# A graph layer and an expert layer on one core: expert pages laid out in two phases, and a second accumulation bank for one of the dense products

## The chip, the core and the metric

The kernel runs on one core of a Trainium2 chip. The metric is the device time of one execution in microseconds (us); lower is better. The core has a matrix engine (PE in the profile), a vector engine (DVE), a scalar engine (ACT), GpSimd (POOL) and SyncE (SP). Each works through its own instructions in order and waits on semaphores. SP issues plain transfers, POOL issues indirect ones (gathers and scatters by a list of row numbers); both kinds run on the same 16 DMA engines. PE writes into eight accumulation banks of 128 x 512 floats.

## What is computed

There are 10000 rows of 512 values (padded to 10112 = 79 tiles of 128), 5000 edges and 8 experts.

```
x = x + gnn(layernorm(x)):
    support = xn @ w1;  trans = xn @ w2 + b2;  gate = sigmoid(xn @ w3 + b3)
    agg[src] += support[dst] * edge_weight          (5000 edges)
    out = relu(agg + b1);  result = trans + gate * (out - trans)
x = x + ffn(layernorm(x)):
    logits = xn @ Wg;  the two best of 8 experts per row, softmax of their logits
    y = sum over these two e of share_e * ((silu(xn @ W[e]) * (xn @ V[e])) @ W2[e])
```

Every row goes through exactly two experts. The pair (a, b) of a row is its class; there are 28 classes. The kernel sorts the rows by class into pages of 128 rows, so that a page needs the weights of two experts only. With 28 classes there can be up to 106 pages (the constant `PAGES`); the last ones may be empty, and they are run all the same.

## The kernel before

It has three stages, and PE's work in each is written out in a fixed order.

**Edges.** The first 15 tiles go through the gate and trans products alone. Then 40 edge tiles (k = 0 to 39) are interleaved with 20 more tiles: per k, PE forms edge sums, a message product and one gate or trans product. POOL gathers edge rows, and for each k issues `add_edges(k)` (L599): an indirect transfer that adds the 128 messages to rows of `agg` in memory. It waits for the landing of the add before it (`added`), because two adds may hit one row. After it, POOL computes `edge_rstd(k + 4)`, without which DVE can't normalise edge tile k + 4. SP loads tiles and edge lists ahead; at k = 2 it also writes blanks into the table `slots` (L482).

**Turns.** The remaining 44 tiles (t = 35 to 78) take one turn each (`TURNS` = 44). A turn runs the gate product and the trans product of tile t (12 matmuls of 512 columns each) and, beside them, for one or two earlier tiles: the mix with `agg`, the second layer norm, a transpose, the router's logits, and, for each group of 4 tiles, the class of every row (`classes`), the count of rows per class (`count_members`, POOL L688), the rank of every row in its class (`ranks`) and the place where its entry goes (`slots_of`). `put_slots` (POOL L700) scatters the entries (row number, scale, two shares) of 4 tiles into `slots`, one indirect transfer per tile. All of it is staggered: what a tile's group needs last comes 4 turns after its mix, so that the loop has 5 more turns without a product (`LAST_TURN` = TURNS + 5). The trans product waits until DVE has taken the trans product before it out of the one bank they share (`trans_sb`, L1039). Then comes the layout, once for all pages: count the pages of each class, give each page a number, gather their entries (`page_meta`, POOL L725), transpose them into `row_of` and `tables`.

**Pages.** For each of 106 pages: POOL gathers its 128 rows (`load_page`, L736, 8 pages ahead), PE transposes them (L1381), ACT and DVE split them into a high and a low part, PE multiplies with the two experts (L1534, L1536), DVE and ACT form the hidden values, PE transposes (L1544) and multiplies back (L1552), ACT copies the result out of its bank (`experts_copy`, L937), and POOL adds it to the output rows in memory (L748). The result buffer `page_out` has three slots: ACT's copy for page s waits for the landing of the store of page s - 3. POOL's order in this loop is load of page s + 8, wait for the copy of page s, store of page s. PE's order in iteration s is transpose of page s + 2, hidden products of page s + 1, transpose of the hidden values of page s, back product of page s - 1.

## Time and profile before

| | us |
|---|---|
| median of 3 runs | 1235.16 (1233.57 to 1235.39) |
| the profiled execution's own time | 1238.37 |
| its span | 1236.6 |
| PE busy | 1118.9 (90%) |
| DVE busy | 908.2 (73%) |
| POOL busy | 902.1 (73%) |
| ACT busy | 618.3 (50%) |

A row of the timeline gives the start in us from the span's start, the duration, the engine, the line, the operation with what it writes and reads, how many were merged, and in brackets how long the engine was idle just before and what ended that. Waits give a sum, how often and the longest. The edge stage ends near 410 us, the turns near 812 us, and the first page's rows reach PE near 862 us.

### The profile page before, as it was taken

How to read it: one execution, taken by the hardware profiler on the slowest of the kernel's cores; microseconds unless marked ns; L12 is line 12 of the kernel's file. 1: busy time of each engine (PE TensorE's matmuls, PEld its weight loads, DVE VectorE, ACT ScalarE, POOL GpSimd, SP SyncE). 2: the span in 40 equal slices, each digit the busy share in tenths (PEclk: the TensorE clock that was granted, in tenths of full speed). 3: DMA queues.
4: the chain of work that ended last, by engine and by line, in shares of the span. 5: the costliest groups of instructions: out<-in, count | busy, mean ns of one | idle time of the engine just before them, and what ended most of it. 6: DMA issues, size and time to landing. Idle time of an engine off the chain costs nothing. (4 is left out here: it accounts for less than half of the span.)

```text
span 1236.6 us, 23609 instructions
## 1 busy us (share of the span) xinstructions
PE 1118.9 (90%) x6486; PEld 963.2 (78%) x6486; DVE 908.2 (73%) x2165; ACT 618.3 (50%) x1539; POOL 902.1 (73%) x1007
## 2 busy tenths in 40 slices
PE   4898989999999799989799999972999999999997
PEld 2687877777878588777687877761999999999996
DVE  6557588887886488878988888862677777777775
ACT  2333333333333265567465656550566666666664
POOL 1767377767775558878888889885588888788885
PEclk9899989999999898989999999965899999999999
DMA  8999866676675766867566766721477778787620
GB/s 298 333 376 364 288 154 155 168 167 146 162 173 116 256 220 214 225 202 217 191 216 190 239 194 194 227 69 38 96 137 137 132 138 142 137 142 137 100 32 1
DMA packets 115323, 220.27 MB, mean 178 GB/s; under 512 B 21322, under 2 KB 26442, under 8 KB 115200
## 3 DMA queue, kind: packets, MB, share of 16 engines
q1 hardware_dynamic: 79520, 155.95, 38.6%
q0 software_dynamic: 35680, 62.81, 28.8%
q8 instruction: 61, 1.00, 0.3%
q14 instruction: 62, 0.51, 0.1%
HBM read 129.79 MB, written 103.05 MB: 188 GB/s over the span
## 5 line engine op out<-in xcount | busy, mean ns | idle before, releaser
L1376 PE MATMUL bank<-w_hi,xT_hi 128*128 128x512 f32 x624 | 262.4, 421 | 34.0 <-DVE gate_in L1029 17.3
L1376 PE MATMUL bank<-w_hi,xT_lo 128*128 128x512 f32 x624 | 252.6, 405 | 0.0
L1376 PE MATMUL bank<-w_lo,xT_hi 128*128 128x512 f32 x624 | 251.2, 403 | 0.0
L1534 PE MATMUL bank<-wV_parts,pageT_hi 128*128 x848 | 212.8, 341 | 1.8 <-DVE pageT_lo L958 1.8
L748 POOL DMA_INDIRECT out_rows<-page_out,row_of x106 | 169.9, 1603 | 53.4 <-issue 35.6
L1536 PE MATMUL bank<-wV_parts,pageT_lo 128*128 x848 | 189.7, 224 | 0.0
L1376 PEld LDWEIGHTS bank<-w_hi,xT_hi 128*128 128x128 f32 x624 | 122.7, 197 | 63.1 <-DVE gate_in L1029 19.4
L1536 PEld LDWEIGHTS bank<-wV_parts,pageT_lo 128*128 128x128 f32 x848 | 164.3, 194 | 0.0
L1534 PEld LDWEIGHTS bank<-wV_parts,pageT_hi 128*128 128x128 f32 x848 | 161.6, 191 | 2.3 <-issue 2.2
L736 POOL DMA_INDIRECT page_x<-out_rows,row_of x106 | 120.6, 1137 | 40.7 <-issue 30.6
L1376 PEld LDWEIGHTS bank<-w_hi,xT_lo 128*128 128x128 f32 x624 | 121.9, 195 | 27.9
L1376 PEld LDWEIGHTS bank<-w_lo,xT_hi 128*128 128x128 f32 x624 | 122.9, 197 | 24.6 <-issue 0.8
L599 POOL DMA_INDIRECT agg<-messages_out,target x40 | 65.7, 1642 | 89.9 <-DVE target L1137 52.2
L958 DVE TENSOR_TENSOR xT_lo<-xT_in,xT_hi 128x512 fp32r<-128x512 f32 x79 | 78.7, 997 | 54.1 <-ACT xT_hi L778 53.7
L793 ACT ACTIVATE base_gate<-gate_in 128x512 f32<-128x512 f32 x79 | 49.7, 629 | 114.6 <-DVE gate_in L1029 114.6
L700 POOL DMA_INDIRECT slots<-meta,slot_i x79 | 85.6, 1084 | 26.0 <-issue 19.0
L1336 DVE TENSOR_TENSOR z<-bank,z_low 128x256 f32<-128x256 f32 x106 | 45.0, 425 | 76.8 <-ACT z_low L918 76.8
L553 POOL TENSOR_TENSOR a_rs<-a_ve,minus_half 128x1 f32<-128x1 f32 x79 | 50.2, 635 | 70.1 <-ACT a_ve L784 57.7
L1552 PE MATMUL bank<-wO_hi,hT 128*128 x212 | 92.0, 434 | 0.1
L1456 PEld LDWEIGHTS bank<-wg_c,x1T 128*128 128x128 f32 x632 | 80.0, 199 | 12.9 <-ACT x1T L869 10.3
L1552 PE MATMUL bank<-wO_lo,hT 128*128 x212 | 83.5, 394 | 0.0
L1456 PE MATMUL bank<-wg_c,x1T 128*128 128x8 f32 x632 | 78.2, 258 | 4.9 <-ACT x1T L869 4.9
(189 smaller groups left out, 2788.8 us busy)
## 6 DMA issues: line engine op xcount, KB each, us to landing
agg<-b_all SPq DMA_DIRECT2D x20, 1024.0 KB, 5.6
xT_in<-in_xT SPq DMA_DIRECT2D x79, 256.0 KB, 3.9
x_in<-in_x SPq DMA_DIRECT2D x79, 256.0 KB, 3.1
agg_in<-agg SPq DMA_DIRECT2D x79, 256.0 KB, 4.5
out_rows<-x SPq DMA_DIRECT2D x79, 256.0 KB, 4.7
lead_rows<-base_gate SPq DMA_DIRECT2D x35, 512.0 KB, 3.9
lead_in<-lead_rows SPq DMA_DIRECT2D x35, 512.0 KB, 5.7
slots<-page_meta SPq DMA_DIRECT2D x1, 4480.0 KB, 24.3
```

Of the source, the lines that this page charges most:

```text
L553: nc.gpsimd.tensor_tensor(a_rs[t % 2][:, :], a_ve[t % 2][:, :], minus_half[:, 0:1], ALU.pow).then_inc(a_rstd, 1)
L599: pool.indirect_dma_start(out=agg, out_offset=bass.IndirectOffsetOnAxis(ap=target[:, k:k + 1], axis=0), in_=edge_msg[k % EDGE_SLOTS], in_o ...
L700: pool.indirect_dma_start(out=slots, out_offset=bass.IndirectOffsetOnAxis(ap=slot_i[:, q, j:j + 1], axis=0), in_=meta[:, q, j, :], in_offs ...
L736: pool.indirect_dma_start(out=page_x[s % PAGE_RING][:, :], out_offset=None, in_=out, in_offset=bass.IndirectOffsetOnAxis(ap=row_of[:, s:s ...
L748: pool.indirect_dma_start(out=out, out_offset=bass.IndirectOffsetOnAxis(ap=row_of[:, s:s + 1], axis=0), in_=page_out[s % 3][:, :], in_offs ...
L793: nc.scalar.activation(base_gate[t % 4][:, 1, :], gate_in[t % 2][:, :], ACT.Sigmoid).then_inc(gate_rdy, 1)
L958: nc.vector.tensor_tensor(out, whole, f32(high), ALU.subtract).then_inc(done, 1)
L1376: last = nc.tensor.matmul(ps, a[:, c, :], b[:, c, :], start=n == 0, stop=n == len(terms) - 1)
L1456: last = nc.tensor.matmul(p_lg[b % 2][:, 0:NE], x1T[b % 2][:, c, :], wg_c[:, c, :], start=c == 0, stop=c == C - 1)
L1534: nc.tensor.matmul(out_hi_lo, hi[:, c, :], weights[:, bass.ds(pair[e] * 2 * P, 2 * P)], start=c == 0, stop=False)
L1536: done = nc.tensor.matmul(out_hi_lo[:, 0:P], lo[:, c, :], weights[:, bass.ds(pair[e] * 2 * P, P)], start=False, stop=c == C - 1)
L1552: done = nc.tensor.matmul(p_y[s % 2][:, :], hT[s % 2][:, e, :], wOp[b][:, bass.ds(pair[e], 1), :].rearrange("p a d -> p (a d)"), start=n = ...
```

## The change

Three things are changed.

1. **Two phases of pages.** After the first 14 groups (56 tiles) every class has a known number of full pages; at least 28 of them exist whatever the data (`EARLY`). These 28 are laid out during turns 37 to 43, in steps that hang on the ends of turns, and their first 6 row gathers are issued in turn 43. The page loop starts with them. The last groups (17, 18 and 19) are counted, ranked and scattered inside the first iterations of the page loop, the layout of the other 78 pages follows in iterations 8 to 17. Empty turns 45 to 48 are gone.
2. **Banks.** The trans products of odd tiles go to a second bank, so that one waits for the DVE pass two tiles back. The hidden transposes and the back product of the page loop have one bank each in place of two, and the logits of a turn share one.
3. **Copies.** The gathers of the early pages are issued before the last rows of `out` are stored. SP copies the input rows of the 23 late tiles (9 and 14 tiles) from `x` to `out`, in two transfers in the edge stage (k = 8 and 12).

The same arithmetic is done for every row. The diff, cut to its core:

```diff
-EARLY_PAGES = 7
+EARLY_RING = 6
 PAGE_RING = 10
 GROUP = 4
+READY = 14
...
+    EARLY = (READY * GROUP * P - NCLS * (P - 1)) // P
+    LAID = [EARLY, PAGES - EARLY]
...
-        p_x1T, p_lg, p_rank, p_mean = bank[2:4], bank[4:6], bank[6], bank[7]
+        p_x1T, p_lg, p_rank, p_mean = bank[6:8], bank[5], bank[4], bank[3]
-        p_class, p_meta = bank[6], bank[7]
-        p_pageT, p_z, p_hT, p_y = bank[0:2], bank[2:4], bank[4:6], bank[6:8]
+        p_class = (bank[3], bank[7])
+        p_pageT, p_z, p_hT, p_y = bank[2:4], bank[0:2], bank[5], bank[6]
...
+        def p_trans_of(t):
+
+            return bank[2] if t >= LEADS and t % 2 == 1 else p_trans
...
+        COUNT_IN = closes[READY - 1] + 5
+        FIRST_IN, WHERE_IN, GATHER_IN, FIELDS_IN, LOAD_PAGES_IN = [COUNT_IN + n for n in (1, 2, 3, 5, 6)]
...
+        COUNT_AT = 8
+        FIRST_AT, WHERE_AT, GATHER_AT, FIELDS_AT = [COUNT_AT + n for n in (2, 4, 5, 9)]
...
+        MEMBERS_AT, BEST_AT = {TURNS - 1: 0, TURNS: 4}, 2
+        RANKS_AT = {TURNS - 3: 0, TURNS - 2: 1, TURNS - 1: 3, TURNS: 6}
+
+        def done_at(at, s):
+            return [g for i in sorted(at) if at[i] == s for g in closed_in(i)]
...
+                if k in (8, 12):
+
+                    late = sorted(u for u in order[READY * GROUP:] if (u < LEADS) == (k == 8))
+                    rows = slice(late[0] * P, (late[-1] + 1) * P)
+                    sp.dma_start(out[rows, :], x[rows, :]).then_inc(blanked, 16)
...
+            def gather_meta(h):
+
+                groups = READY if h == 0 else GROUPS
+                for q in range(2):
+                    pool.wait_ge(meta_st[q], 16 * sum(size(g) for g in range(q, groups, 2)))
+                pool.wait_ge(blank_rdy, 4 + 2 * h)
+                pool.wait_ge(page_rdy, h + 1)
+                pool.indirect_dma_start(
+                    out=page_meta[0:LAID[h], :], out_offset=None, in_=slot_pages,
+                    in_offset=bass.IndirectOffsetOnAxis(ap=phases[h]["page_i"][:, 0:1], axis=0),
+                    bounds_check=NCLS * CAP_PAGES - 1, oob_is_err=False,
+                ).then_inc(page_meta_ld, 16)
...
+                if EARLY_RING <= s < PAGE_RING:
+                    pool.wait_ge(trans_ps, TILES)
...
+                if i == GATHER_IN:
+                    gather_meta(0)
+                if i == LOAD_PAGES_IN:
+                    for s in range(EARLY_RING):
+                        load_page(s)
...
                 ).then_inc(out_st[s % 3], 16)
+                for g in done_at(RANKS_AT, s):
+                    put_slots(g)
+                if s == 1:
+                    for g in closed_in(TURNS):
+                        b_rstd_of(g)
+                for g in done_at(MEMBERS_AT, s):
+                    count_members(g)
+                if s == GATHER_AT:
+                    gather_meta(1)
 
...
+            def fields(h):
+                n = LAID[h]
+                act_e.wait_ge(row_rdy, h + 1)
+                nc.scalar.activation(phases[h]["tables"][:, :, :], p_class[h][:, META_AT:META_AT + META * n].rearrange(
+                    "p (f s) -> p f s", f=META), ACT.Copy).then_inc(tables_rdy, 1)
...
+                if i == COUNT_IN:
+                    pages_of_classes(0)
+                if i == FIRST_IN:
+                    pages_in_order(0)
+                if i == WHERE_IN:
+                    pages_found(0)
+                if i == FIELDS_IN:
+                    rows_found(0)
+                    blank_meta()
+                    blank_rows(5)
...
-                after(pe, trans_sb, t)
-                product(p_trans[:, :], xTp[t % 2], w2p).then_inc(trans_ps, 1)
+                after(pe, trans_sb, t - 1 if t >= LEADS else t)
+                product(p_trans_of(t)[:, :], xTp[t % 2], w2p).then_inc(trans_ps, 1)
...
+            def find_fields(h):
+                n = LAID[h]
+                pe.wait_ge(page_meta_ld, 16 * (h + 1))
+                by_field = page_meta[0:n, :].rearrange("p (s f) -> p s f", f=META)
+                for f in range(META):
+                    done = nc.tensor.transpose(p_class[h][:, META_AT + f * n:META_AT + (f + 1) * n], by_field[:, :, f],
+                                               ident[0:n, 0:n])
+                done.then_inc(meta_ps, 1)
...
-                after(pe, hT_lo, s - 1)
+                after(pe, hT_lo, s)
...
-                after(pe, out_rdy, s - 1)
+                after(pe, out_rdy, s)
...
+            for b in mixed_in(TURNS):
+                x1_transpose(b)
+                if s == 0:
+                    logits(TURNS)
+                    pe.wait_ge(lg_sb, TILES)
+                    pe.wait_ge(x1T_sb, TILES)
                 h_transpose(s)
                 if s > 0:
                     experts_out(s - 1, pairs.pop(s - 1))
+                for g in done_at(RANKS_AT, s):
+                    ranks(g)
+                if s == COUNT_AT:
+                    count_classes(1)
+                if s == FIRST_AT:
+                    first_pages(1)
+                if s == WHERE_AT:
+                    find_pages(1)
+                if s == FIELDS_AT:
+                    find_fields(1)
```

POOL's program at the passage from turns to pages, before (L700 puts entries, L674 to L678 form scales, L688 counts, L725 gathers the entries of all pages, L736 loads a page, L748 stores one):

```order
L700 DMA slots<-meta,slot_i 286720x4 x4
L674 TENSOR_SCALAR meta<-b_ssq 128x3
L676 COPY meta<-ids 128x3
L678 TENSOR_TENSOR meta<-meta,minus_half 128x3
L688 TENSOR_TENSOR earlier_of<-earlier_of,member 128x28 x7
L700 DMA slots<-meta,slot_i 286720x4 x7
L725 DMA page_meta<-slots,page_i 106x512
L736 DMA page_x<-out_rows,row_of 128x512 x9
L748 DMA out_rows<-page_out,row_of 10112x512
```

And in the changed kernel, from the last sum of the turns on (L616 is that sum, L772 loads a page, L707 are the last two mixes, L805 stores a page, L742 puts entries, L730 counts):

```order
L616 TENSOR_TENSOR base_gate<-trans,x_in 128x512
L772 DMA page_x<-out_rows,row_of 128x512 x6
L707 TENSOR_TENSOR x_2<-x_2,base_gate 128x512
L707 TENSOR_TENSOR x_3<-x_3,base_gate 128x512
L714 TENSOR_SCALAR meta<-b_ssq 128x4
L716 COPY meta<-ids 128x4
L718 TENSOR_TENSOR meta<-meta,minus_half 128x4
L772 DMA page_x<-out_rows,row_of 128x512 x3
L805 DMA out_rows<-page_out,row_of 10112x512
L742 DMA slots<-meta,slot_i 286720x4 x4
L730 TENSOR_TENSOR earlier_of<-earlier_of,member 128x28 x4
L772 DMA page_x<-out_rows,row_of 128x512
```

The 11 puts and 7 counts of the last three groups, which stood ahead of all loads and stores, now stand between the stores of pages 0 to 6; the gather of the entries of the other 78 pages stands after the store of page 13.

SP's queue in the edge stage, before (L437 loads an edge list, L421 and L417 a tile, L444 stores one):

```order
L437 DMA src_row<-in_src_rows 128x128 x2
L421 DMA xT_in<-in_xT 128x512
L417 DMA x_in<-in_x 128x512
L444 DMA lead_rows<-base_gate 128x1024
L437 DMA src_row<-in_src_rows 128x128 x2
```

And the same stretch in the changed kernel (L525 is the new copy):

```order
L473 DMA src_row<-in_src_rows 128x128
L525 DMA out_rows<-in_x 48x12288
L473 DMA src_row<-in_src_rows 128x128
L457 DMA xT_in<-in_xT 128x512
L453 DMA x_in<-in_x 128x512
L480 DMA lead_rows<-base_gate 128x1024
```

The copy of 9 tiles stands between two edge lists, in 48 pieces; that of 14 tiles, in 64 pieces, stands in the same way four edge tiles later.

## Rows read from the trace of the kernel before

**Rows 1.** Engines by stretch: length, busy us of PE, PEld, DVE, ACT, POOL, clock, DMA.
```profile
550.00:600.00 50.00, 44.51 (x241) 37.57 (x240) 42.77 (x93) 31.11 (x84) 44.01 (x47) 0.95 0.72 213
...
825.00:850.00 25.00, 9.57 (x43) 7.98 (x43) 9.24 (x52) 3.90 (x17) 16.31 (x23) 0.50 0.04 12
...
900.00:1000.00 100.00, 100.00 (x767) 93.43 (x765) 74.08 (x178) 63.30 (x149) 82.10 (x59) 1.00 0.78 136
```

**Rows 2.** Timeline between the last product of the turns and the first pages.
```profile
811.79 0.40 PE L1376 MATMUL bank<-w_hi,xT_lo 128*128 128x512 f32 x1
...
817.83 2.93 POOL L688 TENSOR_TENSOR earlier_of<-earlier_of,member 128x28 fp32r<-128x28 f32 x4
...
821.34 3.58 PE L1456 MATMUL bank<-wg_c,x1T 128*128 128x8 f32 x16 [2.31 <-ACT x1T L869]
...
821.94 2.48 POOL L667 TENSOR_TENSOR x<-x,base_gate 128x512 f32<-128x512 f32 x2
...
847.86 1.67 POOL L725 DMA_INDIRECT page_meta<-slots,page_i  x1 [2.19 <-issue]
855.81 0.98 PE L1512 MATMUL bank<-ident,page_meta 106*128 106x106 f32 x4 [12.39 <-DMA page_meta<-slots,page_i]
...
858.04 1.06 POOL L736 DMA_INDIRECT page_x<-out_rows,row_of  x1 [8.51 <-DVE row_of L1322]
...
860.70 1.00 POOL L736 DMA_INDIRECT page_x<-out_rows,row_of  x1 [0.30 <-issue]
...
869.41 1.08 PE L1381 MATMUL bank<-ident,page_x 128*128 128x128 f32 x4
```

**Rows 3.** Timeline, one iteration in the middle of the page loop.
```profile
1039.87 0.60 PE L1381 MATMUL bank<-ident,page_x 128*128 128x128 f32 x4
...
1041.00 0.59 ACT L937 ACTIVATE page_out<-bank 128x512 f32<-128x512 f32 x1
1041.06 1.18 POOL L736 DMA_INDIRECT page_x<-out_rows,row_of  x1 [0.31 <-issue]
...
1042.55 1.61 POOL L748 DMA_INDIRECT out_rows<-page_out,row_of  x1 [0.30 <-issue]
...
1043.27 0.60 PE L1381 MATMUL bank<-ident,page_x 128*128 128x128 f32 x4
```

**Rows 4.** DMA issues over the whole program: count, median us to landing.
```profile
out_rows<-page_out,row_of POOLq DMA_INDIRECT x106, 4.9
```

**Rows 5.** Timeline, POOL's routing work of the last groups.
```profile
832.93 0.20 POOL L674 TENSOR_SCALAR meta<-b_ssq 128x3 f32<-128x3 f32 x1 [1.25 <-DMA slots<-meta,slot_i]
...
834.22 1.19 POOL L688 TENSOR_TENSOR earlier_of<-earlier_of,member 128x28 fp32r<-128x28 f32 x4
...
838.38 0.96 POOL L700 DMA_INDIRECT slots<-meta,slot_i  x1 [0.30 <-issue]
```

**Rows 6.** Timeline, POOL's edge adds 1, 2, 3 and 33.
```profile
142.98 1.59 POOL L599 DMA_INDIRECT agg<-messages_out,target  x1 [9.29 <-ACT messages_out L822]
...
153.23 1.57 POOL L599 DMA_INDIRECT agg<-messages_out,target  x1 [6.83 <-DMA agg<-messages_out,target]
...
160.27 1.69 POOL L599 DMA_INDIRECT agg<-messages_out,target  x1 [0.30 <-issue]
...
369.26 1.68 POOL L599 DMA_INDIRECT agg<-messages_out,target  x1 [0.30 <-issue]
```

**Rows 7.** DMA from 120 to 150 us: GB/s in 40 slices, issues.
```profile
GB/s 377 218 265 374 255 156 206 296 386 416 401 406 406 415 412 377 382 401 407 404 385 314 218 235 270 358 352 369 374 338 223 247 337 350 305 290 227 275 292 94
...
slots<-page_meta SPq DMA_DIRECT2D x1, 4480.0 KB, 24.3
...
agg<-messages_out,target POOLq DMA_INDIRECT x2, 10.6
```

**Rows 8.** The same from 180 to 230 us.
```profile
agg<-messages_out,target POOLq DMA_INDIRECT x7, 5.8
```

**Rows 9.** Waits from 450 to 800 us: sum, times, longest.
```profile
PE bank L1376 <- DVE trans L1039: 13.1, 9, 3.6
```

More of the change, by code:

```diff
@@ L1476, in _, with count_classes, first_pages, find_pages @@
             pe.wait_ge(rounded, 2)
-            for i in range(LAST_TURN):
+            def count_classes(h):
+                if h == 0:
+                    counts, tiles = earlier_of[:, READY % 3, 0, :], READY * GROUP
+                else:
+                    last = GROUPS - 1
+                    full = size(last) == GROUP
+                    counts = earlier_of[:, (last + 1) % 3, 0, :] if full else earlier_of[:, last % 3, size(last), :]
+                    tiles = TILES
+                pe.wait_ge(counted, tiles)
+                nc.tensor.matmul(p_class[h][0:NCLS, 0:1], f32(counts), f32(ones[:, 0:1]), start=True,
+                                 stop=True).then_inc(class_ps, 1)
+            def first_pages(h):
+                pe.wait_ge(class_step, (3, 16)[h])
+                nc.tensor.matmul(p_class[h][0:NCLS, 1:2], behind[0:NCLS, 0:NCLS], phases[h]["class_pages"][:, :],
+                                 start=True, stop=True).then_inc(class_ps, 1)
+            def find_pages(h):
+                v, n = phases[h], LAID[h]
+                pe.wait_ge(class_step, (9, 22)[h])
+                nc.tensor.matmul(p_class[h][0:n, 2:3], v["page_row"][:, :], f32(ones[0:NCLS, 0:1]), start=True, stop=True)
+                for e in range(2):
+                    done = nc.tensor.matmul(p_class[h][0:1, EXPERT_AT[e]:EXPERT_AT[e] + n], class_cols[:, 1 + e:2 + e],
+                                            v["in_class"][:, :], start=True, stop=True)
+                done.then_inc(page_ps, 1)
+            def find_fields(h):
+                n = LAID[h]
+                pe.wait_ge(page_meta_ld, 16 * (h + 1))
[4 more added lines that the diff above has]
+                done.then_inc(meta_ps, 1)
+            for i in range(TURNS + 1):
                 t = LEADS + i
@@ L1486, in _ @@
                     trans_product(t)
-                for b in mixed_in(i - 1):
-                    logits(b)
+                logits(i - 1)
                 if i in MEAN_IN:
@@ L1564, in _ @@
             hidden_products(0, pairs[0])
+            for b in mixed_in(TURNS):
+                x1_transpose(b)
             for s in range(PAGES):
```

364 lines of the change are left out of this document (218 added, 146 removed).

## The prediction

> **What bounds the kernel now.** I read the engines by stretch first, then the timeline where PE is idle, then one iteration of the page loop, then the waits. In the page loop PE is busy for all of 100 us at full clock [rows 1]; in the turns for 44.5 of 50 us at a clock of 0.95 [rows 1]; between them, from 825 to 850 us, for 9.6 of 25 us at 0.50, the lower of its two levels (1.2 of 2.4 GHz) [rows 1]. The last product of the turns ends at 812.2 and page iteration 0 begins at 869.4 [rows 2]. These 57 us are what the two phases can take away from. They hold POOL's end of the routing, a gather of the entries (847.86, PE goes on at 855.81, 7.95 us later) and the first page loads (858.04) [rows 2].
>
> The page loop is where the routing goes, so the question is who has room there. An iteration takes 1043.27 - 1039.87 = 3.40 us [rows 3]. POOL's rows fill it: load 1.18, gap 0.31, store 1.61, gap 0.30, together 3.40 [rows 3]. Some of this hides a wait: ACT's copy ends at 1041.59 and the store's row begins 0.96 later, and a load with nothing in its way takes 1.00 and 0.30 [rows 2, 3]. So POOL by itself needs 3.21 to 3.40 us per page. It has at most 0.19 us to spare for each, although the page calls it 73% busy. What POOL is given in the loop makes it late, and it hardly catches up.
>
> How late may it be? A store begins 2.68 us after the start of iteration s + 2 (1042.55 - 1039.87) [rows 3] and lands 4.9 us later [rows 4], at 7.6. The copy that reuses its buffer begins three iterations later at 10.2 + 1.13 = 11.3 [rows 3]. That is 3.7 us of room. The single bank of the back product leaves a little more: the copy ends 1.7 us into the iteration, and the back product that waits for it is the last piece of PE's 3.4 us (0.7 us, an estimate). After about 4.4 us PE pays for everything.
>
> **The change, part by part.** The sum is made against the profiled execution's own 1238.4 us; the median of the runs is 3.2 us lower, and I carry the difference over.
>
> *Start of the pages.* POOL is the one to follow. Its count of group 17 ends at 820.8 [rows 2]. The new gather in turn 40 adds 1.67 + 0.30 = 2.0 us in front, as POOL has hardly a gap in the turns (44.0 of 50 us busy, gaps of 0.3 not counted) [rows 1, 2]: 822.8. The last sum takes 1.2 (to the next row at 821.94): 824.0. Six loads of 1.30 [rows 2] end at 831.8, two mixes of 1.24 [rows 2] at 834.3. PE transposes these two tiles and starts iteration 0 at about 836. The other way: first load to iteration 0 was 869.41 - 858.04 = 11.4 us [rows 2], and 824.3 + 11.4 = 835.7. So the loop starts 33.4 us earlier.
>
> *The first 18 iterations.* Before, iteration 18 begins at 1039.87 - 32 x 3.40 = 931.2 (1039.87 is iteration 50) [rows 3]. Now POOL sets it. Store 0 comes 13.2 us after the loop's start: two iterations 6.8; half clock at first 0.5 (869.41: transposes of 1.08 in place of 0.60 [rows 2, 3]); logits of the last two tiles 1.8, half of the 3.58 at half clock [rows 2], and 1.4 for ACT's copies and a rank product, an estimate; 2.7 to the store. From there to the second gather POOL has in its row 14 stores of 1.91 (26.7), 13 loads of 1.30 (16.9), 11 puts of 0.96 + 0.30 (14.0) [rows 5], two counts, 1.19 and 2.93 for four tiles [rows 2, 5], say 3.2 together, and one scale group 1.3 (832.93 to 834.22) [rows 5]: 62.1, and 0.3 for the gap. The gather starts at 75.6. PE's transposes of the entries stand at the end of iteration 17 and wait for it: 7.95 for the gather, 1.1 for themselves [rows 2], 84.7 after the start, at 920.7. Behind this wait on PE are all products of page 17 and later, and DVE and ACT stand with it. PE would have been there at about 836 + 61 + 7 for its own added work (the 3.2 above, the other ranks, the layout products, 0.98 for the last [rows 2]) = 904, so of 33.4 us won it loses 23. Iteration 18 begins 10.5 us earlier than before. Waits of this size were followed by half clock at 825 to 850 [rows 1]; I take 1.5 us off. This term: 9.0 us won. Both ends: with counts at 2.93 each, POOL at 3.40 per page and the gather's landing as slow as the adds beside other traffic (10.6) [rows 7], about 1 us; with none of POOL's lateness reaching PE, 26.
>
> *Copies.* 23 tiles of 256 KB are 6.03 MB, moved in the edge stage. There the period is (369.26 - 160.27) / 30 = 6.97 us per edge tile [rows 6], and POOL's chain of adds sets it: an add waits for the landing of the one before, 5.8 us [rows 8], and frees the scale that edge tile k + 4 needs. The trace has a transfer like it: the blanks, 4480 KB on the same queue, landed in 24.3 us, and adds beside them in 10.6 in place of 5.8 [rows 7, 8]. The add after it came 10.25 us later (142.98 to 153.23) [rows 6], 3.3 more than the period. The lower end is one such add, 3.3 us, for both copies. The upper is the whole DMA time of the copies at the highest rate seen, 416 GB/s [rows 7]: 14.5 us. I take the middle, 9.0 lost. By the Trainium skill (DMA: Bandwidth & Descriptors, section on queues, rings and completion order) a DMA engine changes between queues only after a packet of several descriptors. By it each engine would work off its three or four large pieces before the rows of an add, and the copies would cost their full time; the adds' 10.6 beside the blanks agree in direction.
>
> *Turns.* PE waited 13.1 us, nine times, for DVE's pass over the trans bank [rows 9]. The second bank takes that wait away, but the next gate product waits for DVE too (its pass over the gate bank and the low part of the next tile), and DVE, 42.8 of 50 us busy [rows 1], is late for that as well. What is late next is the gate pass. Ends: 0 and 13.1 won; I take 5. Against it stand four small layout steps at the ends of turns 37, 38, 39 and 42. DVE waits for PE in each before its trans pass, and POOL's sum and the next mixes queue behind it. Ends: nothing, if DVE has that time, and 4 x 3.6 = 14 us, PE's longest wait for DVE in that stretch [rows 9]; I take 2, near the low end, since DVE has until the next turn to make up for it. Net 3 won. The single banks for hidden transposes and back product cost nothing while POOL is on time.
>
> Sum: 1238.4 - 9.0 + 9.0 - 3.0 = 1235.4, less 3.2: **1232 us**. With its terms' ends this case alone spans 1223 to 1242.
>
> **Rivals.**
>
> *A. The rings absorb POOL's work.* Then PE pays only its own 7 us: 1238.4 - 26.4 + 9 - 3 - 3.2 = 1215. For it: PE stands still at times, and POOL uses that time. Against: 3.7 us of room for 18.5 us of work.
>
> *B. The copies cost more than the pages win (slower).* Adds 0 to 2 took 23 us beside the blanks where 14 is normal: 9 us for two adds. If the two copies meet four adds, 18 us: 1238.4 - 9 + 18 - 3 - 3.2 = 1241. It decides above 14.5 us. Place: edge tiles 8 to 16. For it: POOL waits for a landing in each period. Against: at 416 GB/s both are over in 14.5 us, two adds' time.
>
> *C. The first phase is late.* DVE's waits at the ends of turns 37 to 42 push the mixes, POOL gets to its six loads 8 us later: 1240.
>
> *D. The second bank gives back its whole 13.1 us*, 8.1 more than taken above: 1224. For it: nine waits have that one name. Against: DVE is 86% busy in the turns [rows 1].
>
> **How the numbers follow.** The main case has 0.37, A 0.15, B 0.25, C 0.12, D 0.11. Within 0.2% (2.5 us, about what a measurement of this kernel can tell from no change) lies a part of the main case, with a bit of C. Faster: A, D and 0.18 of the main case, 0.44. Slower: B, most of C and 0.06 of the main case, 0.40. Same: 0.16. Range: 1214 to 1246.
>
> **What would show it.** The start of the page loop near 836 and iteration 18 near 921; POOL without a gap from store 0 to the second gather; PE waiting for ACT's copies or for counts in iterations 3 to 10 and some us for the entries in iteration 17; add landings near 10 us at edge tiles 8 to 16 and a stage longer by 9; the wait for the trans pass gone, that for the gate pass grown. I am wrong if PE has no idle time in iterations 0 to 17, or if the edge stage keeps its length.

## The result, and the profile after

The changed kernel takes 1269.34 us (median of 4 runs, 1265.83 to 1272.76); the kernel before, on the same chip, 1235.28 us (1233.57 to 1236.03). The ratio is 1.0281, with a 95% interval of 1.0259 to 1.0303. So the change costs 34 us. The prediction was 1232, in a range of 1214 to 1246.

I cut both profiled executions at the same four events. First the kernel before, from its timeline (start us, length, engine, line, operation): the last edge add, the last pass over a transform, and the page transposes that open iteration 18. Iteration 0 begins at 869.41 [rows 2], the span is 1236.6.

```profile
406.81 1.60 POOL L599 DMA_INDIRECT agg<-messages_out,target  x1 [1.68 <-issue]
...
816.58 0.74 DVE L1039 SCALAR_TENSOR_TENSOR trans<-bank,a_rs,b_all 128x512 f32<-128x512 f32 x1
...
931.18 0.60 PE L1381 MATMUL bank<-ident,page_x 128*128 128x128 f32 x4
```

The same events in the changed kernel, with the beginning of iteration 0 (848.89):

```profile
420.63 1.62 POOL L639 DMA_INDIRECT agg<-messages_out,target  x1 [1.59 <-issue]
...
832.41 0.75 DVE L1128 SCALAR_TENSOR_TENSOR trans<-bank,a_rs,b_all 128x512 f32<-128x512 f32 x1
...
848.89 1.06 PE L1543 MATMUL bank<-ident,page_x 128*128 128x128 f32 x4
...
935.77 0.60 PE L1543 MATMUL bank<-ident,page_x 128*128 128x128 f32 x4
```

The span after is 1267.4 us.

| stretch | before | after | difference |
|---|---|---|---|
| start to last edge add | 406.8 | 420.6 | +13.8 |
| to the last transform pass | 409.8 | 411.8 | +2.0 |
| to page iteration 0 | 52.8 | 16.5 | -36.3 |
| iterations 0 to 17 | 61.8 | 86.9 | +25.1 |
| iteration 18 to the end | 305.4 | 331.6 | +26.2 |

The sum is +30.8, the difference of the two spans. The seam between turns and pages shrinks, and most of what it gives is lost again in iterations 0 to 17, both as forecast. Two rows stand out: the edge stage, and the 88 iterations behind the second layout, where I had expected nothing.

**Edge stage.** POOL's adds in the changed kernel; in brackets the idle time ahead and what ended it. Behind each copy one add comes late, 14.43 and 18.30 us after the one before it, where 7 is the rule.

```profile
171.31 1.69 POOL L639 DMA_INDIRECT agg<-messages_out,target  x1 [0.30 <-issue]
...
185.74 1.57 POOL L639 DMA_INDIRECT agg<-messages_out,target  x1 [10.90 <-DMA agg<-messages_out,target]
...
206.31 1.60 POOL L639 DMA_INDIRECT agg<-messages_out,target  x1 [0.30 <-issue]
...
224.61 1.58 POOL L639 DMA_INDIRECT agg<-messages_out,target  x1 [14.85 <-DMA agg<-messages_out,target]
```

The two copies among the DMA issues of the same kernel (KB, us to landing):

```profile
out_rows<-in_x SPq DMA_DIRECT2D x1, 3584.0 KB, 17.4
...
out_rows<-in_x SPq DMA_DIRECT2D x1, 2304.0 KB, 11.5
```

**Iterations 0 to 17.** The engines over these iterations, in the kernel before and then in the changed one (length, busy us of PE, PEld, DVE, ACT, POOL, clock, DMA):

```profile
869.40:931.20 61.80, 61.80 (x467) 57.95 (x467) 45.12 (x109) 38.09 (x90) 42.64 (x32) 0.98 0.63 112
...
848.90:935.80 86.90, 74.71 (x505) 68.87 (x505) 52.30 (x154) 42.33 (x105) 56.71 (x54) 0.85 0.53 97
```

Of the 25.1 us that they lose, PE is idle for 12.2. It is also busy for 12.9 us more, and not all of that is added work: it works 18.9 us at a granted clock of 0.50, before 3.0. That is about 8.0 us lost to the clock (an estimate: half of the difference), and leaves 4.9 for the added work.

**Pages.** The engines by stretch show PE no longer full in the page loop, in 900 to 1000 us as against the 100.00 busy us of before [rows 1]; from 1210 us on, where the page loads have ended, it is full again:

```profile
900.00:1000.00 100.00, 97.79 (x732) 88.93 (x732) 71.87 (x180) 59.88 (x140) 76.62 (x59) 1.00 0.74 133
...
1210.00:1240.00 30.00, 29.91 (x231) 27.89 (x230) 21.62 (x52) 18.98 (x44) 21.55 (x17) 1.00 0.12 12
```

From page 30 to page 95 the pages take 3.71 us each, by the starts of ACT's copies (3.40 before), and at some of them PE stands idle just ahead of the hidden transposes (L1733) with "issue" as the cause: it waits for nothing that another engine signals. The idle time shown is less than what the pages lose, as the ends of matmuls are modelled and cover part of a gap. What stands ahead of L1733 in PE's queue is the reading of the two experts of a page out of a table into registers (L1712, in the kernel before L1523). These reads are the place. Changed kernel first, all reads, those of 940 to 960 and those of 940 to 1200 us (columns: count, ns shortest/median/longest, first and last start):

```profile
L1712 PEldq TENSOR_LOAD <-pair_i x212: 298/304/979, 840.7 to 1248.4; - x106
...
L1712 PEldq TENSOR_LOAD <-pair_i x12: 300/303/304, 940.1 to 957.5; - x12
...
L1712 PEldq TENSOR_LOAD <-pair_i x142: 298/305/979, 940.1 to 1199.2; - x142
```

And the kernel before:

```profile
L1523 PEldq TENSOR_LOAD <-pair_i x212: 297/302/486, 863.0 to 1220.8; - x106
...
L1523 PEldq TENSOR_LOAD <-pair_i x153: 297/302/420, 941.6 to 1199.8; - x153
```

Before, a read takes 0.30 us and two of 212 take more than 0.35. After, 75 of 212 do, up to 0.98. They are not there at once: from 940 to 960 us all twelve are short and a page takes 3.39; POOL is then still late and has only its 0.30 us between rows. From about 970 us on POOL idles ahead of its stores, is on time, and the long reads begin. Here is such a case, from the timeline of the changed kernel:

```profile
1041.24 1.58 POOL L805 DMA_INDIRECT out_rows<-page_out,row_of  x1 [1.39 <-issue]
1042.21 0.60 PE L1543 MATMUL bank<-ident,page_x 128*128 128x128 f32 x4
1043.12 1.15 POOL L772 DMA_INDIRECT page_x<-out_rows,row_of  x1 [0.31 <-issue]
1043.34 0.59 ACT L1009 ACTIVATE page_out<-bank 128x512 f32<-128x512 f32 x1
1044.94 0.41 PE L1733 MATMUL bank<-ident,h 128*128 128x128 f32 x2 [0.34 <-issue]
```

The reads of this stretch, one by one:

```profile
L1712 PEldq TENSOR_LOAD <-pair_i x1: 301/301/301, 1042.9 to 1042.9; - x1
L1712 PEldq TENSOR_LOAD <-pair_i x1: 979/979/979, 1043.5 to 1043.5; - x1
L1712 PEldq TENSOR_LOAD <-pair_i x1: 851/851/851, 1046.9 to 1046.9; - x1
L1712 PEldq TENSOR_LOAD <-pair_i x1: 303/303/303, 1048.1 to 1048.1; - x1
```

And the DMA in it, in two stretches (the last two columns: share of the DMA engines, GB/s):

```profile
1042.80:1043.30 0.50, 0.50 (x8) 0.50 (x6) 0.50 (x2) 0.45 (x1) 0.19 (x2) 1.00 0.00 0
1043.30:1043.70 0.40, 0.40 (x6) 0.40 (x5) 0.28 (x2) 0.40 (x2) 0.40 (x1) 1.00 1.40 92
```

POOL's store ends at 1042.82, and about 0.5 us later its row packets set in: 0 GB/s until 1043.30, 92 from there. The second read begins at 1043.5, in that moment, and ends at 1044.49. The hidden transposes follow 0.45 us later; PE had nothing left to do. I call this time, from the end of a page's second read to its hidden transposes, the lead of PE's queue. PE's queue has little to make up for it with: from the end of this read to the next one at 1046.9 are 2.4 us, and two reads with the step between them take 0.95, together 3.35 of a page's 3.38 to 3.40. Every long read goes straight into the period, and lead once lost is won back by some hundredths of a us per page only.

The kernel before, in the iteration of [rows 3]: its reads begin at 1040.1 and 1040.8, and the store's packets set in 0.2 us after the second has ended (108 GB/s from 1041.25). The transposes come at 1042.11, 1.05 us behind the second read.

```profile
L1523 PEldq TENSOR_LOAD <-pair_i x1: 299/299/299, 1040.1 to 1040.1; - x1
L1523 PEldq TENSOR_LOAD <-pair_i x1: 303/303/303, 1040.8 to 1040.8; - x1
```

Its DMA by stretch:

```profile
1040.75:1041.25 0.50, 0.50 (x7) 0.50 (x6) 0.50 (x2) 0.50 (x2) 0.19 (x2) 1.00 0.10 33
1041.25:1041.65 0.40, 0.40 (x7) 0.40 (x5) 0.37 (x2) 0.34 (x1) 0.40 (x1) 1.00 1.53 108
```

The same order of events shows over all reads of the changed kernel. Of 64 that begin at most 0.2 us behind the end of a store's row on POOL (or before that end) none takes over 0.35 us, of 102 that begin 0.2 to 1.4 us behind it 72 do, of 36 that begin later 2 (ten more come before the first store). In the kernel before, only 6 of its reads begin in that stretch.

### The profile page after: what moved, and what is told of

Same layout as the page of the kernel before. It is cut to its first block, busy times and chain, and to the rows that moved or that the text cites. A ratio compares the mean times of both kernels' runs of the same rounds, so it can differ in the third digit from the quotient of the medians.

```text
span 1267.4 us, 23595 instructions
## 1 busy us (share of the span) xinstructions
PE 1142.6 (90%) x6500; PEld 976.0 (77%) x6500; DVE 905.4 (71%) x2175; ACT 618.4 (49%) x1505; POOL 896.9 (71%) x1008
## 4 chain that ended last, share of the span: by engine, by line
PE 34%; POOL 27%; DMA 14%; issue 12%; DVE 7%; ACT 5%; SPq 1%; POOLq 1%; ACTq 0%; DVEq 0%
PE bank L1723 10%; PE bank L1741 7%; DMA agg<-messages_out,target 7%; POOL slots L742 6%; PE bank L1538 5%; DMA edge_x<-in_x,dst_i 4%; POOL x L707 4%; PE bank L1725 4%; PE bank L1543 4%; POOL base_gate L616 4%; PE bank L1733 3%; POOL agg L639 2%; POOL keep L621 2%; POOL base_gate L626 2%; ACT deviations L922 2%
## 5 line engine op out<-in xcount | busy, mean ns | idle before, releaser
L805 POOL DMA_INDIRECT out_rows<-page_out,row_of x106 | 167.4, 1579 | 89.9 <-ACT page_out L1009 55.1
L1723 PE MATMUL bank<-wV_parts,pageT_hi 128*128 x848 | 215.4, 344 | 1.9 <-DVE pageT_lo L1047 1.9
L1725 PEld LDWEIGHTS bank<-wV_parts,pageT_lo 128*128 128x128 f32 x848 | 167.0, 197 | 0.0
L1723 PEld LDWEIGHTS bank<-wV_parts,pageT_hi 128*128 128x128 f32 x848 | 164.4, 194 | 2.3 <-issue 2.3
L772 POOL DMA_INDIRECT page_x<-out_rows,row_of x106 | 113.6, 1072 | 32.5 <-issue 30.9
L1047 DVE TENSOR_TENSOR xT_lo<-xT_in,xT_hi 128x512 fp32r<-128x512 f32 x79 | 72.1, 912 | 58.5 <-ACT xT_hi L844 58.0
L742 POOL DMA_INDIRECT slots<-meta,slot_i x79 | 86.5, 1095 | 23.2 <-issue 20.2
L983 ACT ACTIVATE pageT_hi<-bank 128x512 fp32r<-128x512 f32 x106 | 63.3, 597 | 75.2 <-PE bank L1543 75.0
L1620 PEld LDWEIGHTS bank<-wg_c,x1T 128*128 128x128 f32 x632 | 77.8, 195 | 13.8 <-ACT x1T L935 11.6
L922 ACT ACTIVATE deviations<-x 128x512 f32<-128x512 f32 x79 | 49.8, 630 | 72.1 <-POOL x L707 69.0
```

What stands on the lines that cost most here:

```text
L742: pool.indirect_dma_start(out=slots, out_offset=bass.IndirectOffsetOnAxis(ap=slot_i[:, q, j:j + 1], axis=0), in_=meta[:, q, j, :], in_offs ...
L772: pool.indirect_dma_start(out=page_x[s % PAGE_RING][:, :], out_offset=None, in_=out, in_offset=bass.IndirectOffsetOnAxis(ap=phases[h]["row ...
L805: pool.indirect_dma_start(out=out, out_offset=bass.IndirectOffsetOnAxis(ap=phases[h]["row_of"][:, n:n + 1], axis=0), in_=page_out[s % 3][: ...
L922: nc.scalar.activation(deviations[:, :], x1[b % X1_RING][:, :], ACT.Copy, accum_out=b_sum[:, b % 2:b % 2 + 1]).then_inc(b_summed, 1)
L983: nc.scalar.activation(pageT[s % 2][0][:, :, :], chunked(p_pageT[s % 2]), ACT.Copy).then_inc(pageT_hi, 1)
L1047: nc.vector.tensor_tensor(out, whole, f32(high), ALU.subtract).then_inc(done, 1)
```

## The experiments

All times are medians of three rounds and a profiled run (4 to 7 runs); the kernel before was timed beside each group at 1234.1 to 1236.0 us.

**First group: what lengthens the pages, and what the copies cost.**

e1 gives the back product a second bank again, from page 11 on; e2 does the same for the hidden transposes.

```diff
+        def p_y_of(s):
+            return bank[4] if s >= 11 and s % 2 == 1 else p_y
...
-                after(pe, out_rdy, s)
+                after(pe, out_rdy, s if s <= 11 else s - 1)
```

> The changed kernel, with a second PSUM bank for the back product from page 11 on (bank 4, free by then); nothing else. After the change the pages 30 to 95 take 3.71 us each in place of 3.40, and PE's queue is held by the reads of the expert pair: in 75 of 212 reads over 0.35 us, up to 0.98, in place of 0.30. Theory 1 (lost lead): with one bank the PE queue waits in front of the back product until ACT has emptied the bank, so it dispatches with less lead, its reads of the pair fall into the time in which POOL issues a page load, are stretched there, and PE stands still. Then this kernel's pages return to 3.40 us, no read is longer than 0.5, and the time is 1269 - 0.31 x 80 = about 1244. Theory 2 (POOL's phase alone): the reads collide because POOL is no longer late; the bank has nothing to do with it: 1269, period 3.7, reads as long as before. Theory 3 (bank of the hidden transposes): 1269.

Measured: 1267.43 us (1264.38 to 1270.32), period of pages 30 to 95 3.72, reads up to 1.01 us. Theory 1 falls.

> The changed kernel, with a second bank for the hidden transposes from page 11 on, and still one for the back product. Theory 1 (lost lead through the back product's bank): no change, 1266 to 1271, period 3.7. Theory 2 (POOL's phase alone): no change either. Theory 3 (bank of the hidden transposes): period 3.40, about 1244.

Measured: 1268.29 us (1266.53 to 1274.13), period 3.73. Theory 3 falls. The single banks cost nothing that these runs can tell.

e3 takes the reads away.

```diff
-                        pairs[s + 2] = pair_of(s + 2)
+                        pairs[s + 2] = pairs[0] if s % 2 == 0 else pairs[1]
```

> The changed kernel without the pair reads in the page loop: PE's queue keeps the experts of pages 0 and 1 for all pages (this leaves out the choice of the experts; same matmuls, same banks). Theories 1 and 2 both say the stretched reads are what holds PE: period 3.40 or less (bounded by PE's 3.38 or POOL's 3.24 to 3.40), 1269 - 26 = about 1243 or a little below. Theory 3, or a direct wait of PE for ACT's copy out of the single bank: period stays 3.7, 1269.

Measured: 1241.54 us (1241.28 to 1243.94). PE is full again in its page loop, at 3.39 us per page:

```profile
1000.00:1100.00 100.00, 100.00 (x770) 93.58 (x769) 74.01 (x177) 63.26 (x148) 77.97 (x60) 1.00 0.72 126
```

The reads are what the pages lose their time by. The time falls by 27.8 us, all that the pages had lost. As this run takes whole reads away, 0.95 us of the queue per page, it does not yet tell that their stretching is what hurts; e9 below keeps them.

e4 moves the copies out of the edge stage into the turns, one tile in each.

```diff
-                if k in (8, 12):
...
-                    sp.dma_start(out[rows, :], x[rows, :]).then_inc(blanked, 16)
...
+                if i < TILES - READY * GROUP:
+                    u = order[READY * GROUP + i]
+                    sp.dma_start(out[u * P:(u + 1) * P, :], x[u * P:(u + 1) * P, :]).then_inc(copied, 16)
```

> The changed kernel, with the copies of the 23 late tiles taken out of the edge stage and put into the turns 0 to 22, one tile of 256 KB in each. The edge stage after the change is 13.8 us longer than before (last add at 420.6 in place of 406.8), with two adds that came 14.4 and 18.3 us after the one ahead in place of 7. Theory: the two copies are all of it, and the turns have room for 256 KB each: last add near 403 to 407 (the start of the stage was 3 us earlier), time 1269 - 14 to -18 = 1251 to 1255. Rival: the added DMA work costs the same wherever it stands (the turns have 0.67 of the DMA engines busy): 1265 to 1270. Rival: the edge stage is longer because of something else (the second bank, order of the tiles): last add stays at 420.

Measured: 1250.88 us (1249.74 to 1254.02), 18.5 less than the changed kernel. The last add is back, and no add behind the sixth waits more than usual:

```profile
403.70 1.62 POOL L639 DMA_INDIRECT agg<-messages_out,target  x1 [1.75 <-issue]
```

That is 16.9 us earlier than with the copies, and 3.1 earlier than in the kernel before, which has none (in e12, which has the copies in the turns too, 6.1 earlier). So the 13.8 us of the table are less than what the copies cost; what these 3 to 6 us come from is not shown. The turns, with the copies in them, are as long as before (400.3 us between the passes of tiles 35 and 78; before 399.6).

**Second group: which work of POOL stretches the reads.**

e5 makes POOL wait ahead of the load of page s + 8.

```diff
             for s in range(PAGES):
+                if s + PAGE_RING - 2 < PAGES:
+                    pool.wait_ge(hT_ps, s + 3)
                 load_page(s + PAGE_RING - 2)
```

> The changed kernel; POOL's load of page s + 8 now waits until PE has transposed the hidden values of page s + 2, so that it is issued behind PE's reads of the pair and not beside them. The reads lie 1.7 to 0.75 us ahead of the hidden transposes, the page load now 2.0 to 0.9 ahead of them. Theory 2 (POOL is on time after the change, its load comes earlier against the reads and stretches them): reads back to 0.30 us, pages 3.40, 1269 - 24 = about 1245. Rival a: it is not the load but other work beside the reads (DVE's low part, ACT's copy) or the stores, which now lie beside them: reads stay long, 1265 or more. Rival b: the wait makes POOL late, its cycle grows over 3.40 and the pages with it: 1250 to 1265 without long reads.

Measured: 1256.05 us (1253.78 to 1260.84), period 3.52. Better, and by none of the two accounts alone. The wait moves the store as well, since it stands behind the load on POOL: it now begins 3.1 us behind ACT's copy in place of 0.8. Reads are still long (63 of 212), but now the first of a page and by less:

```profile
L1714 PEldq TENSOR_LOAD <-pair_i x56: 298/304/801, 1001.2 to 1097.6; - x56
```

> The changed kernel without the page loads after page 40 (this leaves out the gather of 65 pages; PE works on what stands in the buffers). The pair reads stay. Theory 2: no read after page 33 is stretched, page period 3.38, some 70 pages at 0.31 less: 1269 - 20 = 1245 to 1249. Rival (DVE, ACT or the stores stretch the reads): reads of up to 0.98 in all pages, 1266 to 1270.

Measured: 1262.58 us (1258.41 to 1266.01). The reads from 1000 to 1100 us are as long as ever, without a page load near them:

```profile
L1715 PEldq TENSOR_LOAD <-pair_i x55: 299/457/1007, 999.2 to 1099.5; - x55
```

Theory 2 in this form falls: it is not the load. From page 83 on the same run has no long read and 3.39 us per page to its end, with all stores. So the same instructions run in two ways. In the good one the lead is 1.05 us, as in the kernel before; in the other the reads lie at least 0.3 us later and in the packets' onset.

> The changed kernel with one bank for the transform in the turns, as before the change. In the prediction the second bank was worth 5 us of 0 to 13.1. The turns took as long after the change as before it, or 2 us longer (last trans pass 832.4 - 430.7 = 401.7 us after that of tile 35; before 816.6 - 417.0 = 399.6). If the bank is worth its 5 and the layout steps cost 7: 1274. If it is worth nothing because the gate pass is late next: 1269, and the layout steps cost 2.

Measured: 1274.78 us (1270.08 to 1279.66), ratio to before 1.0278 to 1.0371, which overlaps with that of the changed kernel. In the profile the turns take 401.2 us with one bank and 401.7 with two, although the wait is back with one:

```profile
PE bank L1538 <- DVE trans L1128: 15.5, 11, 3.0
```

and gone with two, where other waits have grown:

```profile
PE bank L1543 <- POOL x L707: 10.5, 12, 1.3
PE bank L1538 <- DVE gate_in L1118: 5.7, 5, 2.2
```

The bank is worth nothing in the turns. Of the 7.5 us by which the profiled run is longer than that of the changed kernel, 4.7 lie in the edge stage (last add at 425.4), which the edit does not touch; the rest lies behind the turns, with pages at 3.76 us. Why is open.

> The two repairs together: copies of one tile per turn and the page load behind the hidden transposes. If they add up: 1251 - 24 = about 1227, faster than the kernel before (1235). If the load's wait does not help: 1251. If in the page loop something else takes over as soon as the reads are short (POOL with 3.24 to 3.40 us per page): 1227 to 1240.

Measured: 1242.84 us (1239.15 to 1244.44): 1250.88 less 8.0. The wait of e5, worth 13.3 by itself, gives less here; it is not yet the right one.

**Third group: the onset of the store's packets.**

e9 puts the store of page s behind the hidden transposes of page s + 2.

```diff
                 pool.wait_ge(out_rdy, s + 1)
+                pool.wait_ge(hT_ps, min(s + 3, PAGES))
```

> The changed kernel; POOL's store of page s waits besides for PE's hidden transpose of page s + 2, so it begins 1.1 us behind that transpose in place of 0.3. What the runs so far show: without page loads the reads were stretched all the same, so it is not the load; the long reads begin just ahead of or in the moment in which the store's row packets set in (0.6 us behind the end of the store's row on POOL) and end 0.6 to 1.0 us later. Theory 4 (onset of the store's packets): with the store 0.8 us later the onset falls behind the second read (0.1 us ahead of the transposes in place of 0.9): no read over 0.5 us, period 3.39, 1269 - 0.31 x 85 = about 1243. Rival (any DMA work beside the reads stretches them, then the onset's place is not what counts) 1262 to 1270. Rival (POOL gets late by the wait, its cycle over 3.40): 1250 to 1262 with short reads.

Measured: 1244.76 us (1243.48 to 1248.59), 24.6 less than the changed kernel, period 3.40, 13 of 212 reads over 0.35 us. Its timeline shows the store moved: it ends at 1043.07, the second read has ended at 1042.8, and its packets can set in only behind that.

```profile
1040.12 1.05 POOL L772 DMA_INDIRECT page_x<-out_rows,row_of  x1 [0.31 <-issue]
1041.47 1.60 POOL L806 DMA_INDIRECT out_rows<-page_out,row_of  x1 [0.30 <-issue]
...
1043.51 0.40 PE L1734 MATMUL bank<-ident,h 128*128 128x128 f32 x2
```

The two reads of this page, and those of 1000 to 1100 us:

```profile
L1713 PEldq TENSOR_LOAD <-pair_i x2: 299/300/302, 1041.9 to 1042.5; - x2
...
L1713 PEldq TENSOR_LOAD <-pair_i x59: 297/303/508, 1001.4 to 1099.5; - x59
```

The lead here, 0.7 us, is well under the 1.05 of the kernel before, and still PE is full: a lower lead by itself costs nothing, only long reads do.

e10 puts the load of page s + 8 behind the wait for the copy, just ahead of the store.

> The changed kernel; in POOL's page loop the load of page s + 8 stands behind the wait for the copy of page s, in front of the store, and no longer ahead of that wait. The store begins 1.35 us later against PE's transposes: onset of its packets about 0.4 us behind the transposes, and the load's packets set in where the store's did, 0.9 to 0.7 ahead of them. Theory 4 for the store alone: reads short, 1243. If the load's packets do to the reads what the store's do: reads long as before, 1265 or more.

Measured: 1248.71 us (1245.61 to 1249.13), period 3.39, 14 long reads. That is 4 us over e9; iteration 18 begins 4.9 us later than there. The load may stand where the store stood; its packets do not do it here.

```profile
L1712 PEldq TENSOR_LOAD <-pair_i x59: 299/303/436, 1000.1 to 1098.4; - x59
```

e11 adds to the kernel before one disturbance:

```diff
+                        for again in range(4 if s == 20 else 0):
+                            pair_of(s + 2)
                         pairs[s + 2] = pair_of(s + 2)
```

> The kernel before (two banks each, one phase), with the pair of page 22 read four times more than needed in iteration 20, once in the whole loop: 3.8 us of PE's queue. Theory 4 with two steady states (PE's queue 2.0 us ahead and reads that end before the store's packets set in; or 1.7 ahead, reads in the onset, and each long read keeps the lead low): the jolt puts PE 2 to 4 us behind, POOL gets on time, and the kernel before falls into the slow state for some or all of the 85 pages left: 1240 to 1265, with long reads behind page 22. Rival (the state belongs to the change, by its POOL code, banks or tables): 1237 to 1239, no long reads.

Measured: four runs of 1263.49, 1263.38, 1244.17 and 1266.71 us. The profiled one is the first. Up to iteration 20 its reads are as before; behind the jolt they are long, at 3.69 us per page (median 0.36, up to 0.94 from 940 us on):

```profile
L1523 PEldq TENSOR_LOAD <-pair_i x44: 299/302/488, 858.6 to 930.5; - x44
...
L1523 PEldq TENSOR_LOAD <-pair_i x140: 299/362/936, 940.3 to 1199.9; - x140
```

The jolt's own iterations, 20 and 21, took 14.5 us in place of 6.8; the rest of the loss, some 22 us, came from pages whose code is that of before. So the longer pages do not belong to the change. The kernel before could fall into them all along, and one late page can be enough: it was in three of four runs, while that of 1244.17 us is 9 us over the kernel before, little more than the jolt's own 7.7. The clock is not the reason; it was granted at 0.949 to 0.953 in these four runs and at 0.948 to 0.956 in the kernel before beside them.

> Copies of one tile per turn (1251 by itself) and the later store of e9. If the store's onset is the cause: 1251 - 24 to 28 = 1223 to 1227, faster than the kernel before (1234). If it is not: 1243 to 1251.

Measured: 1228.16 us (7 runs, 1225.44 to 1230.87), ratio to before 0.9944, interval 0.9926 to 0.9963. This is the version that beats both kernels, by 0.6% the one before: the two phases, copies in the turns, store behind the transposes. It is 1 us over the upper end of what was expected.

```profile
1000.00:1100.00 100.00, 100.00 (x767) 93.37 (x766) 74.15 (x177) 63.42 (x149) 77.53 (x60) 1.00 0.74 130
```

**Fourth group: what was open.**

> The changed kernel without the stores of pages 41 to 105 (this leaves out their sums into the output); loads and reads of the pair stay. Theory 4 (the onset of the store's packets stretches the reads): no read behind page 44 longer than 0.5 us, period 3.38, 1269 - 0.31 x 60 = 1249 to 1251. Rival (loads or any DMA work do it as well): long reads stay in part of the pages, 1255 to 1270.

Measured: 1251.60 us (1250.09 to 1254.10). With stores, until 1030 us, and without them, from 1060 on:

```profile
L1713 PEldq TENSOR_LOAD <-pair_i x17: 300/349/946, 999.7 to 1029.5; - x17
...
L1713 PEldq TENSOR_LOAD <-pair_i x84: 298/302/327, 1060.0 to 1199.6; - x84
```

No long read is left, with all loads in place. The store is needed for them.

> The changed kernel with the copies left in the edge stage, but one tile of 256 KB for each of the edge tiles 8 to 30, in place of one of 2304 and one of 3584 KB. Theory (one add stands still while a large transfer runs): each small one takes an engine for 0.6 us and an add about as long: last add 2 to 14 us earlier than with the two large ones, time between 1252 and 1267; my value is 1258. Theory (only the amount counts): last add still near 420, 1269.

Measured: 1272.37 us (1270.64 to 1274.32), last add at 424.6. The first theory falls. The small copies stop no single add for long, but every second add comes after 8.3 to 10.0 us in place of 6 to 7: against e4 the last add is 20.9 us later, with the two large copies 16.9. The amount counts, and smaller transfers save nothing.

e15 is e11 with the wait of e9.

> The kernel before with the jolt of e11 (four extra reads of a pair in iteration 20; its four runs were 1244 to 1267) and the later store of e9. Theory 4: the onset no longer meets the reads, all runs 1239 to 1246 and within 4 us of each other, period 3.39 behind page 25. If the later store does not help here: runs up to 1265 with long reads.

Measured: 1243.11 us (1241.38 to 1246.99), period 3.41. The same jolt no longer tips the loop (7 of 220 reads over 0.35 us):

```profile
L1524 PEldq TENSOR_LOAD <-pair_i x152: 297/303/730, 942.4 to 1199.4; - x152
```

Its trace also shows how lead comes back, in page code that is the kernel before's but for the one wait. The long reads of pages 56 and 57 leave it at 0.45 us (transposes at 1068.14). It is 0.76 at page 62, falls to 0.58 at page 63 with a read of 0.44, and is 0.84 at page 72 (1119.18), 1.02 at page 83 and 1.05 at page 96 (1200.70). So it grows by two to six hundredths of a us per page, up to 1.05. In the changed kernel it is 0.54 at page 18, behind the stop at the second layout, and gets to 0.84 at most before long reads set in again at page 26 and hold it near 0.45.

## Why the prediction was wrong, step by step

**Start of the pages: nearly right.** 33.4 us earlier by the sum, 36.3 measured between the last transform pass and iteration 0. By the forecast iteration 0 is at 836; less the 13.8 of the edge stage and the 2.0 of the turns it came at 833.1.

**The first 18 iterations: the sum right, its parts not.** Iteration 18 was to begin at 920.7, and began at 935.8, less 13.8 and 2.0 at 920.0. PE did wait for POOL's routing, but at the counts. Iterations 3 to 7 took 34.0 us in place of 17.0, and PE's waits from 849 to 936 us name them:

```profile
PE bank L1633 <- POOL earlier_of L730: 11.1, 2, 7.5
```

I had the large wait at the second gather, though my list of signs names the counts as well. There PE, arriving at 934.7, waited 0.5 us:

```profile
930.35 1.04 POOL L754 DMA_INDIRECT page_meta<-slots,page_i  x1 [0.31 <-issue]
...
935.22 0.56 PEld L1673 LDWEIGHTS bank<-ident,page_meta 78*128 78x128 f32 x4 [0.53 <-DMA page_meta<-slots,page_i]
```

What POOL is behind is paid once, at the first wait that asks for it. The half clock I had put at 2.0 us in all (0.5 and 1.5). It came three times more inside these iterations (853.9 to 860.7, 870.9 to 877.8 and 888.0 to 898.2 us), and cost about 8.0 by the estimate above, while PE waited 12.2 us where the forecast had some 16 (920.7 less 904). The two misses went against each other; that the seam and these iterations together gave 11.2 where 9.0 was forecast is in part luck.

**From iteration 18 on: the step that failed.** The prediction took the 10.5 us won at iteration 18 unchanged to the end. That rests on a page of 3.40 us, read from one iteration in the middle of the loop [rows 3], and on a check of POOL and the rings only. PE's queue was not in it. The reads took 0.95 of a page there and ended 0.2 us ahead of the store's packets, and nothing kept them apart but the phase into which this loop had settled. The changed kernel, with its stops in iterations 0 to 17, ended in the other phase; e11 shows that a single stop can be enough for that. That it was these stops here is argued, from e11 and from the leads; no run takes them away and leaves the rest. Price 26.2 us, as much as the seam gave net of iterations 0 to 17 (11.2) and 15 more. I had put POOL's lateness down as a danger; it was being on time that hurt. In [rows 3] the store begins 0.96 us behind ACT's copy, in the changed kernel mostly 0.82 behind it, its packets set in that much earlier against the reads, and the reads come 0.3 later. The sentence that the single banks cost nothing was right (e1, e2, and e9 with 3.40 us per page), and the cause was elsewhere.

**Copies: mechanism right, size wrong.** Taken 9.0 of 3.3 to 14.5; measured 18.5 (e4), outside the ends. The upper end divided 6.03 MB by 416 GB/s, the highest rate of a stretch [rows 7]. The delays of the two adds, 14.43 + 18.30 - 2 x 7, are 18.7 us, which is 322 GB/s. An upper bound has to use the rate that the copies reach beside everything else, and the two transfers' own landings, 17.4 and 11.5 us, sum to 28.9. Rival B named this price (18) and place, but its count of adds was wrong: two adds paid it, not four. A cost near the copies' whole time agrees in direction with what I worked out from the Trainium skill's rule (DMA: Bandwidth & Descriptors, section on queues, rings and completion order). Its reason, an engine held by a long packet, is not shown by these runs: e14, with the same bytes in small transfers, cost no less.

**Turns: sign wrong, small.** Forecast 3 won, measured 2 lost. The wait of 13.1 us [rows 9] went, as forecast, and was worth nothing. With two banks PE's waits for POOL's mixes and the gate pass are 7.6 us longer than with one (e7: 7.8 and 0.8 there, 10.5 and 5.7 here), which is half of the 15.5 that went; the turns keep their length all the same. The lower end that I had given for the bank, 0, was the answer.

**Signs that I named.** PE was idle in iterations 0 to 17 and the edge stage grew, so neither of my two tests for being wrong fired, and still the time was wrong: both looked at the places that I had worked out. Of the rivals only B was a part of it. With its 18 for the copies the sum would have been 1241; the rest was in no rival. The span of the main case was also added up wrong: the ends that I gave for its terms (1 to 26 won, 3.3 to 14.5 lost, 0 to 13.1 won, 0 to 14 lost) make 1199 to 1263, not 1223 to 1242. The 1269 measured lies outside that too.

In sum: 1238.4 - 36.3 + 25.1 + 13.8 + 2.0 + 26.2 = 1269.2 by the stretches.

## What to carry to other kernels

Ask of a loop whose pace you carry over what keeps it at this pace: a wait, or a phase. Where the queue of the busiest engine needs nearly as long per iteration as the engine itself (here 3.35 of 3.40 us), any delay in the queue soon shows in full and is won back only slowly, and one stop far ahead can be enough to tip the loop; one jolt in a single iteration is a cheap test for it. A wait that costs nothing, put where it holds the disturbing transfer away from the sensitive instruction, takes most of the luck out (1269.3 to 1244.8 here). A bulk copy belongs into a stage whose critical path has no DMA in it: 6 MB cost 18.5 us beside a chain of dependent transfers, in two pieces or in 23, and nothing in the turns.

## What the runs showed of the hardware

- A read of a register from a table by PE's queue (4 bytes) takes 0.30 us. Begun 0.2 to 1.4 us behind the end of a store's row on POOL, it was mostly longer, up to 1.01 us: over the fifteen traces that have all reads and all stores, 753 of 1065 such reads took over 0.35 us, and 36 of the 1976 begun at other times. The row packets set in about 0.5 us behind that end, so this is from some 0.3 us ahead of their onset to 0.9 behind it; begun later, in the same stream of packets, a read mostly took 0.30 again. The loads' packets did not lengthen it where e10 put them. How the onset delays the read is not shown.
- The store's row packets set in about 0.5 us after the end of its row on POOL.
- The same code ran with 3.40 or 3.7 us per page, and changed from one to the other within one run (e6 at page 83, its cause open, e11 at its jolt). One of eight runs of the kernel before, beside the fourth group, took 1249.74 us where the others took 1233 to 1238; it has no profile, so whether the loop tipped there is open.
- The lead of PE's queue, once lost, came back by two to six hundredths of a us per page (e15), and was gone at the next long read. That is why even the smooth stretches of the changed kernel have the reads nearer to the transposes than before: its lead had not come back yet. e15 shows the same in the kernel before's page code, and e9 that it costs nothing by itself.
